# A fused ViT tower layer: eight-pair routing batches, and projections as three f16 products

**Profiler page.** The page is one execution under the profiler, slowest core; times in us unless marked ns, Lnnn a source line. Parts: engine busy times, 40 slices in busy tenths (PEclk is TensorE's granted clock), DMA queues, the critical chain, the costliest instruction groups (busy, mean ns, idle before and its releaser), DMA issues. The chain is left out here.

```text
span 914.1 us, 27036 instructions
## 1 busy us (share of the span) xinstructions
PE 816.5 (89%) x7876; PEld 751.3 (82%) x7889; DVE 727.9 (80%) x2874; ACT 600.5 (66%) x1378; POOL 581.3 (64%) x670
## 2 busy tenths in 40 slices
PE   3569999999699999999999999249999999999994
PEld 2569999999488888989889999238999999999983
DVE  5779999999678777777777778737888888888872
ACT  2658999999544444444444444038899898989982
POOL 3429999999204655666656557705666666687764
PEclk9779999999799999999999999669999999999997
DMA  9957988984414333322222222322332323233320
GB/s 357 426 204 271 327 305 286 332 292 172 146 32 127 98 87 93 89 77 68 68 73 74 70 70 59 98 56 64 86 88 83 90 76 86 76 90 85 90 71 5
DMA packets 74800, 122.20 MB, mean 134 GB/s; under 512 B 14845, under 2 KB 63359, under 8 KB 72026
## 3 DMA queue, kind: packets, MB, share of 16 engines
q1 hardware_dynamic: 60058, 98.06, 32.3%
q0 software_dynamic: 14080, 22.55, 8.2%
q10 hardware_dynamic: 576, 0.54, 0.2%
HBM read 85.77 MB, written 36.29 MB: 134 GB/s over the span
## 5 line engine op out<-in xcount | busy, mean ns | idle before, releaser
L807 POOL DMA_INDIRECT rows_by_expert<-attn_payload,attn_row_index x192 | 194.5, 1013 | 162.6 <-DVE attn_row_index L1060 108.4
L1406 POOL DMA_INDIRECT out<-ffn_out_rows,ffn_rows x184 | 201.6, 1096 | 108.0 <-DVE ffn_x_n L1467 64.9
L618 PE MATMUL bank<-tok_scaled_weights,tok_x_row 128*128 128x128 f32 x1216 | 144.8, 276 | 4.0 <-DVE tok_scaled_weights L539 3.5
L618 PEld LDWEIGHTS bank<-tok_scaled_weights,tok_x_row 128*128 128x128 f32 x1216 | 140.6, 192 | 7.4 <-DVE tok_scaled_weights L539 6.1
L1435 ACT ACTIVATE ffn_gelu<-bank,b_sb 128x256 f32<-128x256 f32 x368 | 143.8, 481 | 2.6 <-PE bank L1536 2.6
L406 POOL TENSOR_SCALAR tok_scaled_weights<-tok_w,tok_gamma 128x128 f32<-128x128 f32 x169 | 116.7, 700 | 23.1 <-PE bank L603 19.3
L1552 PE MATMUL bank<-w_hi,ffn_gelu_hi 128*128 x736 | 131.1, 219 | 0.0
L1484 DVE TENSOR_TENSOR ffn_gelu_lo<-ffn_gelu,ffn_gelu_hi 128x1024 f16<-128x1024 f32 x92 | 112.7, 1225 | 22.7 <-ACT ffn_gelu_hi L1446 20.6
L1554 PE MATMUL bank<-w_hi,ffn_gelu_lo 128*128 x736 | 130.3, 219 | 0.0
L1553 PE MATMUL bank<-w_lo,ffn_gelu_hi 128*128 x736 | 130.2, 219 | 0.0
L336 ACT ACTIVATE tok_scaled_weights<-tok_w,tok_gamma 128x128 f32<-128x128 f32 x355 | 115.6, 388 | 19.1 <-PE bank L603 8.9
(11 more groups left out here) (206 smaller groups left out, 1976.1 us busy)
## 6 DMA issues: line engine op xcount, KB each, us to landing
tok_x_row<-x_tiles SPq DMA_DIRECT2D x13, 3328.0 KB, 12.3
ffn_rows<-rows_by_expert SPq DMA_DIRECT2D x92, 132.0 KB, 2.2
hnT<-x_img SPq DMA_DIRECT2D x8, 1352.0 KB, 22.2
h_rows<-tok_h_row SPq DMA_DIRECT2D x13, 832.0 KB, 13.1
attn_h_in<-h_rows SPq DMA_DIRECT2D x64, 117.0 KB
attn_w_ffn_f<-w SPq DMA_DIRECT2D x8, 512.0 KB, 3.9
attn_h_in<-h_rows SPq DMA_DIRECT2D x128, 26.0 KB
rows_by_expert<-attn_payload,attn_row_index POOLq DMA_INDIRECT x192
```

The lines of the kernel that those rows point to most:

```text
L618: last = nc.tensor.matmul(o, tile(t, k), wg[:, t % 4, k, :], start=False, stop=k == TILES_IN - 1 and i == n - 1)
L807: nc.gpsimd.indirect_dma_start(out=kept.by_expert[:, :], out_offset=bass.IndirectOffsetOnAxis(ap=idx[0:n, b % 4, 3 * j + k:3 * j + k + 1], ...
L1406: nc.gpsimd.indirect_dma_start(out=out[:, :], out_offset=bass.IndirectOffsetOnAxis(ap=pay[:, j % SLOT_UNROLL, k, D + 3:D + 4].bitcast(I32) ...
```

**Starting point.**

| what | value |
|---|---|
| median of 3 runs | 915.21 us (915.11 to 915.66) |
| profiled execution, its own time | 916.01 us |
| span of its trace | 914.1 us |
| granted TensorE clock, mean | 0.958 |
| TensorE matmul busy | 816.5 us (89%) |
| VectorE busy | 727.9 us (80%) |
| ScalarE busy | 600.5 us (66%) |
| GpSimd busy | 581.3 us (64%) |

**Computes.**

```python
h = tok(x)                                        # 128 images x 169 tokens x 128
# attention, on query = layernorm(h)
q = sigmoid(query @ Wq); k = sigmoid(query @ Wv); v = sigmoid(query @ Wk)
score = q @ k.T / sqrt(128)
masked = where(triu(ones), -inf, score)           # a token sees only those before it
rest = softmax(masked[:, 1:, :])                  # row 0 attends to nothing: zeros
h = h + concat([zeros, rest], 1) @ v
# experts, on xt = layernorm(h)
logits = xt @ Ws + bs; probs = softmax(logits)
routes = argmax(probs)
out = gelu(xt @ W1[route] + b1) @ W2[route] + b2
h = h + out * max(probs)
```

**Modification.** Projections: ScalarE writes the leading f16 part of the weights (times 64) once, and that of a pair's columns one pair ahead (`x_high`); VectorE writes the rests (`x_low`). Queries, keys and values are then three f16 products each, and the tanh takes the 64 back out. Routing: pairs 0 to 39 go in batches of eight, whose choice is finished and whose placing is done one step later than that of small batches. Extra key: an additional row of scores, set to `NO_KEY`, goes into each softmax of the heads, and the maximum with 1e-30 before the reciprocal is taken out. The queries' plus-one is written in place, several buffers share storage, the ring of loaded h has three places instead of four, the ring of FFN weights three instead of four, and the ring of payload 24 pairs instead of 16.

```diff
...
-BATCH = 4
-BATCHES = [(4 * b, 4) for b in range(14)] + [(56, 3), (59, 2), (61, 2), (63, 1)]
+BATCH = 8
+BATCHES = [(8 * b, 8) for b in range(5)] + [(40 + 4 * b, 4) for b in range(4)] + [(56, 3), (59, 2), (61, 2), (63, 1)]
 EXPERTS = 8
...
 MASKED = -30000.0
+NO_KEY = -46.0 * 4.0 * float(np.sqrt(np.float32(D)))
 SCORE_SCALE = 0.25 / float(np.sqrt(np.float32(D)))
...
-        RING = 4 * BATCH
-        HINS = 4
+        RING = 3 * BATCH
+        HINS = 3
+        KEYS = HEAD + 1
         TILES = 3 * BATCH
...
         tqk = sb("tanh_qk", [128, 2, 2, PAIR])
-        q1 = sb("tanh_q_plus_one", [128, 2, PAIR])
+        q1 = tqk[:, :, 0, :]
+        x_hi, x_lo = (sb(n, [128, 2, PAIR], F16) for n in ("x_hi", "x_lo"))
+        p_hi, p_lo = (sb(n, [128, 3, D], F16) for n in ("projection_hi", "projection_lo"))
         v1 = sb("tanh_v_and_twos", [128, 2, 3, D + 1])
...
         hin = sb("h_in", [128, HINS, 3, D])
-        den = sb("denominators", [128, 2, 3])
+        den = sb("denominators", [128, 3])
         pay = sb("payload", [128, RING, 3, PAY])
...
         oh = sb("one_hot", [128, TILES + 1, EXPERTS], BF16)
-        ex = sb("exp_logits", [128, BATCH, 3, EXPERTS])
+        ex = lb
         se = sb("sum_exp", [128, 2, BATCH, 3])
-        rr, rro, pos = (sb("ranks", [128, TILES, EXPERTS]), sb("own_rank", [128, TILES, EXPERTS]),
-                        sb("position", [128, TILES]))
+        rr, pos = sb("ranks", [128, TILES, EXPERTS]), sb("position", [128, TILES])
+        rro = rr
         idx = sb("row_index", [128, 4, TILES], I32)
-        w_ffn = sb("w_ffn_f32", [128, 4, EXPERTS * D])
-        b2 = w_ffn[0:96, 1:4, :]
-        b2_mid = sb("b2_middle", [96, EXPERTS * D], BF16)
+        W_RING = 3
+        w_ffn = sb("w_ffn_f32", [128, W_RING, EXPERTS * D])
+        b2 = w_ffn[0:96, 0:3, :]
+        b2_mid = w_ffn[0:96, 0, 0:EXPERTS * D // 2].bitcast(BF16)
         qk_ps = kept.psum[:, 0:2, 0:PAIR]
...
             return ends[0] if ends else None
+        def large(b):
+            return b is not None and pairs_of(b) > 4
+        def chosen_at(n):
+            b = batch_ending(n - 3)
+            if large(b):
+                return b
+            b = batch_ending(n - 2)
+            return None if large(b) else b
+        def placed_at(n):
+            b = batch_ending(n - 4)
+            if large(b):
+                return b
+            b = batch_ending(n - 3)
+            return None if large(b) else b
...
                 def load_w(i):
-                    if 1 <= i < 4:
+                    if i < W_RING:
                         sp.wait_ge(s_b2_step, 7)
-                    if i >= 4:
-                        sp.wait_ge(s_w_lo, i - 3)
+                    else:
+                        sp.wait_ge(s_w_lo, i - W_RING + 1)
                     src, c = a["w2" if i >= FC else "w1"], i % FC
-                    sp.dma_start(w_ffn[:, i % 4, :], src[:, c * EXPERTS * D:(c + 1) * EXPERTS * D])\
-                        .then_inc(s_w[i % 4], 16)
+                    sp.dma_start(w_ffn[:, i % W_RING, :], src[:, c * EXPERTS * D:(c + 1) * EXPERTS * D])\
+                        .then_inc(s_w[i % W_RING], 16)
...
                         sp.dma_start(b2[:, 0, :], a["b2"].broadcast_to([96, EXPERTS * D])).then_inc(s_b2, 16)
-                        load_w(0)
                     if p == 8:
-                        for i in range(1, 4):
+                        for i in range(W_RING):
                             load_w(i)
-                    i, at = divmod(p - W_FIRST - 6, W_EVERY)
-                    if at == 0 and 0 <= i < 4:
-                        load_w(i + 4)
+                    i, at = divmod(p - W_FIRST - 5, W_EVERY)
+                    if at == 0 and 0 <= i < 2 * FC - W_RING:
+                        load_w(i + W_RING)
                 plan.sync(sp)
...
                 nc.scalar.preload_act_table(ACT.Exp)
+                nc.scalar.activation(p_hi[:, :, :], kept.w_qkv[:, :, :], ACT.Copy, scale=W_SCALE).then_inc(s_phi, 1)
+                def x_high(p):
+                    if p >= 2:
+                        act.wait_ge(s_vps, p - 1)
+                    nc.scalar.activation(x_hi[:, p % 2, :], hnT[:, p * PAIR:(p + 1) * PAIR], ACT.Copy).then_inc(s_xhi, 1)
...
                         act.wait_ge(s_sps, p - 1)
-                    nc.scalar.activation(tqk[:, p % 2, :, :], qk_ps, ACT.Tanh, scale=0.5).then_inc(s_tqk, 1)
+                    nc.scalar.activation(tqk[:, p % 2, :, :], qk_ps, ACT.Tanh, scale=0.5 / W_SCALE).then_inc(s_tqk, 1)
...
                     nc.scalar.activation(v1[:, p % 2, :, 0:D], v_ps[:, 0:3 * D].rearrange("p (k e) -> p k e", k=3),
-                                         ACT.Tanh, scale=0.5).then_inc(s_v, 1)
+                                         ACT.Tanh, scale=0.5 / W_SCALE).then_inc(s_v, 1)
...
+                x_high(0)
                 for n in range(STEPS):
...
                         tanh_qk(n)
-                    if (b := batch_ending(n - 3)) is not None:
+                    if n + 1 < PAIRS:
+                        x_high(n + 1)
+                    if (b := placed_at(n)) is not None:
                         exp_logits(b)
...
                         whole, hi, lo, i = part
-                        act.wait_ge(s_w[i % 4], 16 * (i // 4 + 1))
+                        act.wait_ge(s_w[i % W_RING], 16 * (i // W_RING + 1))
                         nc.scalar.activation(hi, whole, ACT.Copy, scale=W_SCALE).then_inc(s_w_hi, 1)
...
             def _(dve):
+                dve.wait_ge(s_phi, 1)
+                nc.vector.scalar_tensor_tensor(out=p_lo[:, :, :], in0=kept.w_qkv[:, :, :], scalar=W_SCALE,
+                                               in1=p_hi[:, :, :], op0=ALU.mult, op1=ALU.subtract).then_inc(s_plo, 1)
+                def x_low(p):
+                    dve.wait_ge(s_xhi, p + 1)
+                    if p >= 2:
+                        dve.wait_ge(s_vps, p - 1)
+                    nc.vector.tensor_tensor(x_lo[:, p % 2, :], hnT[:, p * PAIR:(p + 1) * PAIR], x_hi[:, p % 2, :],
+                                            ALU.subtract).then_inc(s_xlo, 1)
+                x_low(0)
                 nc.vector.memset(v_ps[96:128, 0:3 * D], 0.0).then_inc(s_init, 1)
-                nc.vector.memset(s_ps[:, 0:E_COLS], MASKED).then_inc(s_init, 1)
+                for at, n, value in ((E_T, E_A, MASKED), (E_A, TOKENS, NO_KEY), (E_Z, TAIL, MASKED), (E_BT, TOKENS, NO_KEY)):
+                    nc.vector.memset(s_ps[:, at:at + n], value).then_inc(s_init, 1)
                 nc.vector.tensor_copy(tri_bf[:, :, :].rearrange("p a b -> p (a b)"), kept.col(C_TRI, 256))\
...
                     nc.vector.memset(v1[:, :, :, D:D + 1], 2.0).then_inc(s_init, 1)
-                    nc.vector.memset(o_ps[96:128, 0:3 * (D + 1)], 0.0).then_inc(s_init, 1)
+                    nc.vector.memset(o_ps[96:128, 0:3 * (D + 1)], 1.0).then_inc(s_init, 1)
                     nc.vector.memset(t_ps[:, 0:3 * D], 0.0).then_inc(s_init, 1)
...
                         dve.wait_ge(s_b2_step, 3)
-                        nc.vector.tensor_copy(b2_mid[:, :], rest).then_inc(s_b2_step, 1)
+                        nc.vector.tensor_copy(b2_mid, rest).then_inc(s_b2_step, 1)
                     if n == 5:
                         dve.wait_ge(s_b2_step, 4)
-                        nc.vector.tensor_tensor(rest2, rest, b2_mid[:, :], ALU.subtract).then_inc(s_b2_step, 1)
+                        nc.vector.tensor_tensor(rest2, rest, b2_mid, ALU.subtract).then_inc(s_b2_step, 1)
                         dve.wait_ge(s_b2_step, 5)
...
                     dve.wait_ge(s_ops, p + 1)
-                    nc.vector.tensor_scalar(den[:, 0, :], o[:, :, D], 1e-30, None, ALU.max).then_inc(s_den, 1)
-                    dve.wait_ge(s_den, 2 * p + 1)
-                    nc.vector.reciprocal(den[:, 1, :], den[:, 0, :]).then_inc(s_den, 1)
-                    dve.wait_ge(s_den, 2 * p + 2)
+                    nc.vector.reciprocal(den[:, :], o[:, :, D]).then_inc(s_den, 1)
+                    dve.wait_ge(s_den, p + 1)
                     dve.wait_ge(s_hin[p % HINS], 48 * (p // HINS + 1))
-                    b = batch_of(p)
-                    if b >= 4:
-                        dve.wait_ge(s_sc[b % 4], scattered(b - 4))
+                    if p >= RING:
+                        b = batch_of(p - RING)
+                        dve.wait_ge(s_sc[b % 4], scattered(b))
                     for k in range(3):
...
                             out=pay[0:N[k], p % RING, k, 0:D], in0=o[0:N[k], k, 0:D],
-                            scalar=den[0:N[k], 1, k:k + 1], in1=hin[0:N[k], p % HINS, k, :],
+                            scalar=den[0:N[k], k:k + 1], in1=hin[0:N[k], p % HINS, k, :],
                             op0=ALU.mult, op1=ALU.add)
...
                         plus_one_q(n)
+                    if n + 1 < PAIRS:
+                        x_low(n + 1)
                     if n == 0:
...
                         rstd(b)
```

(46 more changed lines are left out.)

**Effect.** The edit hardly moved the run time (-0.19%).

| what | before | after |
|---|---|---|
| median, alternating runs on one chip | 915.58 us | 913.73 us |
| ratio to before (95% interval) | | 0.9981 (0.9974 to 0.9987) |
| span of the trace | 914.1 us | 911.9 us |
| TensorE matmul busy | 816.5 us | 803.0 us |
| VectorE busy | 727.9 us | 728.1 us |

The kernel is faster by 1.85 us, 0.2%. TensorE was busy 13.5 us less, as intended, and ScalarE 24.5 us more. VectorE's total did not move.

A forecast was written before the change was run, and what follows sets the result against it. GpSimd's scatters were taken to end the attention stage: 242.6 + 43 x 4.8 + 8.8 + 1.3 = 459 us, plus 125 of scatters, gives 584 instead of 597, 13 us less. Forecast 902 us, range 896 to 910.

The forecast's parts named there:

- TensorE's pace up to step 43: Attention stage: 4.8 us a pair, from 5.15 less 0.31 and 0.18, plus 0.05 for ranks and 0.1 of waiting.
- GpSimd's queue ends the stage: End of attention: pairs 32 to 39 placed at step 43, then pairs 32 to 63 scattered back to back.
- When the scatters end: End of attention: release at 459 us, then 32 x 3.9 = 125 us of scatters, ending at 584 instead of 597.
- what the f16 products save: TensorE's projections: three f16 products instead of f32 save 0.31 us a pair on queries and keys, 0.18 on values.
- the waiting at 0.1: TensorE a pair: 0.1 us estimated, as VectorE's low part lands just ahead of the attended rows and transposes come sooner.
- The average pace used for the early pairs: Attention before the change: (567.7 - 242.6) / 63 = 5.15 us a pair, taken as the base of the new pace.
- The large batches' effect on the pace: TensorE's rank products: up to 0.50 us for four pairs, growing with the square of the batch, +0.05 a pair.
- VectorE's room: VectorE in attention: roughly 0.4 us added, about as much taken off by larger batches and the missing maximum.
- From the last scatter to the FFN: Between attention and FFN: no change counted; only the scatters' end was forecast to move, 13 us sooner.
- The FFN: Stage after attention: forecast as untouched by the change.
- The cost of an f32 product: TensorE's queries and keys: 1.7 ns a column in f32 over 676 columns, against 1.26 for three f16 products.

**Why the prediction was wrong.**

The main cause of the small gain: the attention stage ends with GpSimd's scatters, and the eight-pair batches hold these back until they run in one unbroken queue to the end. Pairs 32 to 39 are released at 466.4 us, and 96 scatters, 1.3 us apart and with no wait for the routing between them, end at 592.7. With four-pair batches and the same f16 products the kernel took 906.3 us instead of 913.7, though TensorE reached its last pair at the same time (557.7 and 557.3 us). Of these 7.4 us about 6 are the later last scatter and about 2 a longer way from there to the FFN, whose cause is open. With eight-pair batches and f32 products it took 917.5 against the 915.65 of the kernel before. So the f16 products by themselves are worth 3.8 us behind large batches; behind small ones they and the rest of the change (extra key, the maximum taken out, the rings, the weights' splits two pairs later) are worth 9.3, and the large batches cost 7.4 of that. The net is the 1.85 us that was measured. The parts of that rest were not measured by themselves.

The prediction knew this queue and counted it, so the queue alone does not explain its miss. **The step that failed is TensorE's pace up to step 43, at which pairs 32 to 39 are placed: 4.80 us a pair were forecast and 4.98 measured.** Most of that is the saving of the f16 products after their waits, forecast at 0.39 us a pair (0.49 less 0.1 of waiting) and measured at 0.20.

- **GpSimd's queue ends the stage, and part of TensorE's gain is lost there.** Forecast and right. The release at step 43 and the unbroken run from there are in the trace. With three large batches instead of five the queue drained by 500 us and the kernel took 905.5 us, so it is the queue at the end that costs, not the large batch as such.
- **When the scatters end.** 13 us less were forecast, with the scatters ending at 584 us; they ended at 592.7. Step 43 was to begin at 450.3 us and began at 459.0: 7.6 us from the pace to there and 1.1 from a later start (245.0 for 243.9). The placing then came 1.4 us sooner than reckoned, and the 96 scatters took 1.5 us longer.
- **The pace: what the f16 products save.** Their own time was right within a tenth in total: queries and keys 1.16 to 0.86 us without waiting (0.30 for the forecast 0.31), values 0.66 to 0.51 (0.15 for 0.18). A whole plain step, one without routing or splits, fell by only 0.26, from 4.89 to 4.63. The logits' wait took back 0.15: ScalarE's 0.48 us copy of the transposed rows was covered by the f32 queries and keys and is not by the f16 ones. Scores took 0.05 more. The prediction put the waiting at 0.1, an estimate without a row behind it, and looked for it in another place (VectorE's low part before the attended rows), where 3.0 us were lost in 10 of the steps from 300 to 560 us, against 15.5 in 43 at the logits. So it missed about 0.13 in a plain step. Steps with routing or splits saved less: over all of the first 43 the kernel with f16 products and small batches took 5.01 us a pair and the kernel before 5.21, which is 0.20 saved and 8 us less over 43 pairs than forecast. With the logits moved behind the attention the step fell from 4.64 to 4.44 us and the kernel from 906.3 to 897.3.
- **The average pace used for the early pairs.** 5.15 us is the mean of all 63 steps of the kernel before; to step 43 it was 5.21. All eight splits of the FFN weights lie there, 0.4 to 1.0 us each on TensorE (seven in the changed kernel, where they begin two pairs later), and so do two steps stretched by the split of b2, the FFN's second bias. That is 0.06 a pair, nearly 3 us. The mean hid a stretch that the sum depended on alone.
- **The large batches' effect on the pace.** They were put at 0.05 a pair for their rank products (the matmuls that count each token's place), 2 us later over 43 pairs. Step 43 in fact began at 459.0 us against 460.2 with small batches, about 1 us sooner. The rank products did cost what was said, 1.21 us for eight pairs against 0.81 for two batches of four. But that was luck in part: growth with the square of the batch, from the 0.50 us that the prediction started with, would be 0.12 a pair and not 0.05. What was not foreseen outweighed them: large batches keep the first batch off the two steps in which VectorE splits b2. These took 13.6 us together before, 13.8 with small batches and f16 products, 9.6 in the changed kernel and 9.8 with large batches and f32 products.
- **VectorE's room.** Right in the total (727.9 and 728.1 us busy).
- **From the last scatter to the FFN.** Taken as unchanged, and 1.9 us longer: from the last scatter's issue to ScalarE's first FFN instruction 8.8 us, where the kernel before has 6.9. The two kernels with five large batches have 8.8, and the other four 6.8 to 7.0. The difference lies behind the landing of the last scatter's data, after which it is 6.2 us instead of 4.3. Of the 11.7 us between 902 and 913.7 the scatters' end is 8.8 and this is 1.9. The cause of this longer way stays open.
- **The FFN.** Right: 311.6 us before, 311.4 after.

The cost of an f32 product was the firm part of the sum. 338 columns for queries took 0.58 us in f32 (1.16 for both), and about 0.144 in one f16 product. The Trainium skill ("FP8 and Floating Point Precision", section "TensorE Precision Notes") says that true FP32 makes four passes through the array. The trace agrees, with a ratio of 4.0, and three products instead of four passes leave the quarter that was saved.

**What to carry to other kernels.**

Find which engine ends the stage before counting what another engine saves. If it is a slow serial one, such as GpSimd with a scatter of 1.3 us for each tile, what counts is when it gets its last large release and how much work stands behind it; make batches small from there on. Large ones earlier cost nothing here as long as their queue drained. When a product is made shorter, look for the copies on other engines that it used to cover, and move the consumer one phase back. Where only the first part of a loop feeds the critical chain, take the pace of that part and not the mean.

**What the runs showed of the hardware.**

- The scatters were issued 1.30 us apart, with median records of 992 to 996 ns, in all six kernels, whether f32 or f16 work ran beside them and with the payload's ring of either size.
- ScalarE's f32 to f16 copy of 128x338 took 479 ns and VectorE's subtraction with an f16 result 508 ns. They lie one pair ahead, and TensorE waited for the result in one place alone, before the first pair (4.1 us). What they cost through the other work of ScalarE and VectorE was not measured by itself.
- The distance from the last scatter's issue to the next stage had two values, 6.8 to 7.0 us and 8.8 us. In the kernels with 8.8 ScalarE had been idle for 22 and 27 us before, in the others for 18 to 19. Whether this is the reason was not tested.
